# Relative attention that weights the input rows instead of value projections, with Wv and Wout folded into one matrix

**Profile.** The page is one execution under the profiler, slowest core; times in us unless marked ns, Lnnn a source line. Parts: engine busy times, 40 slices in busy tenths (PEclk is TensorE's granted clock), DMA queues, the critical chain, the costliest instruction groups (busy, mean ns, idle before and its releaser), DMA issues. The chain is left out here.

```text
span 2199.0 us, 33888 instructions; the slowest of 8 cores (2189.8 to 2199.0 us)
## 1 busy us (share of the span) xinstructions
PE 1935.3 (88%) x12162; PEld 1205.3 (55%) x12162; DVE 1521.8 (69%) x3184; ACT 1023.7 (47%) x1537; POOL 791.0 (36%) x985
## 2 busy tenths in 40 slices
PE   5899879999999999996739999999969999568778
PEld 5788732233333333232629888888857777432256
DVE  5887789999999999991734445444447775367543
ACT  3454537777777777775712222222132231027620
POOL 4357874323321121200442424334345552057220
PEclk9999989999999999998959999999969999669979
DMA  4013643323211212103640300100020000253200
GB/s 129 1 63 122 179 133 98 83 59 83 68 45 51 63 35 59 40 21 100 216 151 1 92 23 23 45 22 30 10 91 24 29 20 11 64 156 110 65 24 10
DMA packets 113641, 145.67 MB, mean 66 GB/s; under 512 B 19268, under 2 KB 88132, under 8 KB 112838
## 3 DMA queue, kind: packets, MB, share of 16 engines
q1 hardware_dynamic: 96946, 106.00, 16.4%
q0 software_dynamic: 15456, 36.46, 5.5%
q10 hardware_dynamic: 1076, 1.06, 0.2%
HBM read 94.15 MB, written 49.03 MB: 65 GB/s over the span
## 5 line engine op out<-in xcount | busy, mean ns | idle before, releaser
L1387 ACT ACTIVATE f_fa_probs<-f_fa_score 128x1024 f32<-128x1024 f32 x576 | 562.2, 1023 | 185.2 <-PE f_fa_score L1535 182.5
L1432 DVE TENSOR_REDUCE f_ready_pm<-f_fa_ring 128x1 f32<-128x512 f32 x980 | 611.3, 683 | 17.1 <-PE f_fa_ring L1508 12.6
L1550 PE MATMUL f_fa_acc<-f_fa_probs,f_fa_va 128*32 128x512 f32 (+1 forms) x2112 | 255.3, 555 | 2.4 <-ACT f_fa_probs L1387 1.1
L1535 PE MATMUL f_fa_score<-f_fa_qs,f_fa_ks 64*128 64x512 bf16 (+1 forms) x1408 | 195.4, 380 | 0.5 <-issue 0.5
L1508 PE MATMUL f_fa_ring<-f_fa_ks,f_fa_qs 64*128 64x512 bf16 x704 | 178.7, 395 | 17.0 <-DMA f_fa_qs<-ffn_qk 11.1
L1508 PEld LDWEIGHTS f_fa_ring<-f_fa_ks,f_fa_qs 64*128 64x128 bf16 x704 | 50.9, 93 | 206.4 <-DVE f_ready_pm L1432 127.7
L1289 POOL CAST f_fa_pair<-f_fa_mx 128x16 bf16<-128x16 f32 (+1 forms) x38 | 7.4, 195 | 379.1 <-DVE f_fa_mx L1440 379.1
L2126 POOL TENSOR_TENSOR fe_hl<-fe_v,fe_hh 128x384 fp32r<-128x384 f32 x88 | 88.9, 1016 | 102.0 <-ACT fe_hh L2181 101.7
L1535 PE MATMUL f_fa_score<-f_ready_qs,f_ready_ks 64*128 64x512 bf16 (+1 forms) x896 | 122.4, 384 | 1.4 <-issue 1.0
L2224 DVE SCALAR_TENSOR_TENSOR fe_acc<-fe_ex,fe_row,fe_acc 128x256 f32<-128x256 f32 x132 | 63.9, 484 | 84.2 <-PE fe_ex L2313 81.1
L3019 POOL TENSOR_TENSOR ra_prod<-ra_q 128x1024 f32<-128x1024 f32 x32 | 72.9, 2277 | 101.6 <-ACT ra_q L3061 101.1
(11 more groups left out here) (483 smaller groups left out, 4718.9 us busy)
## 6 DMA issues: line engine op xcount, KB each, us to landing
ffn_qk<-fr_parts SPq DMA_DIRECT2D x96, 128.0 KB, 2.3
f_fa_raw<-w POOLq DMA_DIRECT2D x20, 512.0 KB, 4.1
fe_row<-sorted_rows SPq DMA_DIRECT2D x10, 780.0 KB, 5.7
f_fa_ks<-ffn_qk SPq DMA_DIRECT2D x52, 128.0 KB, 2.8
f_fa_qs<-ffn_qk SPq DMA_DIRECT2D x72, 64.0 KB
fr_x<-x SPq DMA_DIRECT2D x8, 512.0 KB, 6.7
after_linear<-fr_x SPq DMA_DIRECT2D x8, 512.0 KB, 3.3
ffn_src<-fr_src SPq DMA_DIRECT2D x8, 512.0 KB, 3.5
```

The lines of the kernel that those rows point to most:

```text
L1387: nc.scalar.activation(probs[n % 4][:, :, :], score[n % 2][:, :, :], ACT.Exp, scale=SCALE).then_inc(exp_done, 1)
L1432: nc.vector.tensor_reduce(pm[:, j % 2, j // 4, j // 2 % 2:j // 2 % 2 + 1], bank(x)[:, :], AX.X, ALU.max).then_inc(ring_read, 1)
L1535: mm = nc.tensor.matmul(score[n % 2][:, h], ks[u % NB][rows, part, k * P:(k + 1) * P], qs[u % NB][rows, part, queries], start=part == 0, s ...
L1550: mm = nc.tensor.matmul(acc[32 * s:32 * s + 32, :], va[u % NB][:, k, h, :], probs[n % 4][:, h, at:at + HQ], start=k == 0, stop=k == KT - 1)
```

**Starting point.**

- median of 3 runs: 2203.51 us
- profiled execution: 2200.91 us, span 2199.0 us on the slowest core
- busy, whole span: PE 88%, DVE 69%, ACT 47%, POOL 36%
- relative attention: about 1603 to 1900 us of the span
- round of a middle tile: 30.42 us

**Task.**

```python
mu = jnp.mean(x, axis=-1, keepdims=True)
var = jnp.mean((x - mu) ** 2, axis=-1, keepdims=True)
h = (x - mu) * jax.lax.rsqrt(var + 1e-05) * gamma + beta
pe = _sinusoid_pe(I, D, x.dtype)[::-1]
q = (h @ Wq).reshape(I, B, H, F)
k = (h @ Wq).reshape(I, B, H, F)
v = (h @ Wv).reshape(I, B, H, F)
r = (pe @ Wr).reshape(I, H, F)
content = jnp.einsum('ibnf,jbnf->ijbn', q + u_bias, k)
pos = jnp.einsum('ibnf,jnf->ijbn', q + v_bias, r)
pos = _left_shift(pos)
attn = jax.nn.softmax((content + pos) / sqrt_d, axis=1)
o = jnp.einsum('ijbn,jbnf->ibnf', attn, v).reshape(I, B, H * F)
return o @ Wout + bout
```

**Change tried.** The weights of the softmax are applied to the rows of h itself (256 wide) instead of the values (128 wide for a head). The product of Wv and Wout for each head is computed once, in the first round, as 16 matmuls of unsplit operands into one PSUM bank pair, and split into high and low parts. The weighted rows of the 8 heads (2048 columns) are transposed in two halves and multiplied by the folded matrix. ScalarE puts the rows of the other three batches into PSUM and scales the rows of the first batch; VectorE adds the other three. The rows h have three buffers instead of one and the transposed rows two instead of three. GpSimd scales the rows of the next tile behind the product of the second batch, no longer at the end of a round.

```diff
@@ scalar @@
+            def take_rows(j):
+
+                act.wait_ge(h_ready, 2 * (j + 1))
+                if j:
+                    act.wait_ge(mixed, j * 3 * H)
+                else:
+                    act.wait_ge(fold_lo, B)
+                nc.scalar.copy(h_ps[:, 0:(B - 1) * C], flat(h[:, j % NH, 1:B])).then_inc(h_taken, 1)
+
+            def first_rows(j, half):
+
+                act.wait_ge(soft_chain, (j + 1) * SOFT)
+                if j:
+                    act.wait_ge(o_turned, 2 * j - 1 + half)
+                for n in range(4 * half, 4 * half + 4):
+                    nc.scalar.activation(g[:, n], h[:, j % NH, 0], ACT.Copy, scale=sc[:, 0, n:n + 1]).then_inc(first_mixed, 1)
+
+            def folded_high(i):
+                act.wait_ge(fold_made, i + 1)
+                nc.scalar.copy(flat(wvo_hi[:, 4 * i:4 * i + 4]), h_ps[:, :]).then_inc(fold_hi, 1)
...
             def step(j, b, known):
+                if b == 0 and j == -3:
+                    high()
+                if b == 0 and known(j - 1):
+                    take_rows(j - 1)
                 if known(j):
                     take_query(j, b)
+                if b in (1, 2) and known(j - 1):
+                    first_rows(j - 1, b - 1)
+                if j == 0:
+                    folded_high(b)
...
                 if b == 0:
                     if known(j - 1):
                         exponentials(j - 1)
-                if b == 1:
                     if known(j - 2):
-                        turned_result(j - 2)
+                        turned_result(j - 2, 1)
...
+                if b == 3 and known(j - 1):
+                    turned_result(j - 1, 0)
@@ gpsimd @@
+                if b == 1 and j > 0 and known(j + 1):
+                    scale(j + 1)
                 if b == 1 and measured_item(j) is not None:
                     power(measured_item(j))
 
-                if b == 3 and known(j + 2) and j > -2:
-                    scale(j + 2)
@@ vector @@
-            def mix(j, k):
-
-                dve.wait_ge(v_made, j * B + k + 1)
-                if k:
-                    dve.wait_ge(mixed, (j * B + k) * H)
-                elif j:
-                    dve.wait_ge(o_turned, j)
-                for n in range(H):
-                    f, p1 = slice(n * FE, (n + 1) * FE), sc[:, k, n:n + 1]
-                    if k == 0:
-                        ins = nc.vector.tensor_scalar(o[:, f], v_ps[:, f], p1, None, ALU.mult)
-                    else:
-                        ins = nc.vector.scalar_tensor_tensor(out=o[:, f], in0=v_ps[:, f], scalar=p1, in1=o[:, f],
-                                                             op0=ALU.mult, op1=ALU.add)
-                    ins.then_inc(mixed, 1)
+            def mix(j, half):
+
+                dve.wait_ge(first_mixed, j * H + 4 * (half + 1))
+                dve.wait_ge(h_taken, j + 1)
+                for k in range(1, B):
+                    if k > 1:
+                        dve.wait_ge(mixed, j * 3 * H + half * 12 + (k - 1) * 4)
+                    for n in range(4 * half, 4 * half + 4):
+                        nc.vector.scalar_tensor_tensor(out=g[:, n], in0=h_ps[:, (k - 1) * C:k * C], scalar=sc[:, k, n:n + 1], in1=g[:, n],
+                                                       op0=ALU.mult, op1=ALU.add).then_inc(mixed, 1)
@@ tensor @@
-            def value(j, b):
-                if j or b:
-
-                    pe.wait_ge(mixed, (j * B + b) * H)
-                project(j, b, v_ps, wv_hi, wv_lo, v_made)
+            def fold(i):
+
+                if i:
+                    pe.wait_ge(fold_lo, i)
+                else:
+                    pe.wait_ge(raw_in[0], 16)
+                    pe.wait_ge(raw_in[1], 16)
+                for x in range(4):
+                    n, c = divmod(4 * i + x, CH)
+                    mm = nc.tensor.matmul(h_ps[:, x * C:(x + 1) * C], wvt[:, n, c * P:(c + 1) * P], wout[:, n, :], start=True, stop=True)
+                mm.then_inc(fold_made, 1)
...
+            def turn_result(j, half):
+
+                pe.wait_ge(mixed, j * 3 * H + (half + 1) * 12)
                 pe.wait_ge(hT_lo_ready, min(j + 3, NJ))
-                if j:
-                    pe.wait_ge(oT_lo_ready, j)
-                for n in range(H):
-                    mm = nc.tensor.transpose(tp[:, n * P:(n + 1) * P], o[:, n * FE:(n + 1) * FE], ident[:, :])
+                if j or half:
+                    pe.wait_ge(oT_lo_ready, 2 * j + half)
+                for m in range(H):
+                    n, c = divmod(half * H + m, CH)
+                    mm = nc.tensor.transpose(tp[:, m * P:(m + 1) * P], g[:, n, c * P:(c + 1) * P], ident[:, :])
                 mm.then_inc(o_turned, 1)
...
-                for n in range(H):
-                    mm = three(out_ps, (oT_hi[:, n], oT_lo[:, n]), (wo_hi[:, n], wo_lo[:, n]), n == 0, n == H - 1)
+                for m in range(GC):
+                    mm = three(out_ps, (oT_hi[:, m], oT_lo[:, m]), (wvo_hi[:, m], wvo_lo[:, m]), m == 0, m == GC - 1)
                 mm.then_inc(out_made, 1)
...
             def step(j, b, known):
-                if value_of(j, b) == (0, 0):
-                    pe.wait_ge(split_lo, 2)
-                if value_of(j, b):
-                    value(*value_of(j, b))
-                if b == 1 and known(j - 2):
-                    turn_result(j - 2)
                 if known(j):
                     if b == 0:
                         pe.wait_ge(hT_lo_ready, j + 1)
                         pe.wait_ge(split_lo, 1)
                     query(j, b)
-                if b == 0 and j == 0:
-                    position_columns()
+                if b == 0:
+                    if j == 0:
+                        position_columns()
+                    if known(j - 2):
+                        turn_result(j - 2, 1)
+                if j == 0:
+                    fold(b)
...
+                if b == 3:
+                    if known(j):
+                        turn_positions(j)
+                    if known(j - 1):
+                        turn_result(j - 1, 0)
```

More of the change, by code:

```diff
@@ L2862, in relative_attention @@
     FW = H * FE
-    E, NT = 9, 3
+    E, NT, NH = 9, 2, 3
+    GC = CH * H
     SCALE = 1.0 / C ** 0.5
@@ L2871, in relative_attention @@
         nmean, shift, nhalf = sb("nmean", [P, K4]), sb("shift", [P, K4]), sb("nhalf", [P, K4])
-        h1, h = sb("h1", [P, B, C]), sb("h", [P, B, C])
+        h1, h = sb("h1", [P, B, C]), sb("h", [P, NH, B, C])
         ident, gamma, beta, bout = ready["ident"], ready["gamma"], ready["beta"], ready["bout"]
         wq_hi, wq_lo = sb("wq_hi", [P, CH, FW], F32R), sb("wq_lo", [P, CH, FW], F32R)
-        wv_hi, wv_lo = sb("wv_hi", [P, CH, FW], F32R), sb("wv_lo", [P, CH, FW], F32R)
-        wo_hi, wo_lo = sb("wo_hi", [P, H, C], F32R), sb("wo_lo", [P, H, C], F32R)
-        raw = [ready["raw0"], sb("raw1", [P, 2 * FW])]
+        wvo_hi, wvo_lo = sb("wvo_hi", [P, GC, C], F32R), sb("wvo_lo", [P, GC, C], F32R)
+        oT_hi, oT_lo = sb("oT_hi", [P, GC, P], F32R), sb("oT_lo", [P, GC, P], F32R)
         wr, wqt = ready["wr"], sb("wqt", [P, H, C])
@@ L2885, in relative_attention @@
         hT_hi, hT_lo = sb("hT_hi", [P, NT, CH, G], F32R), sb("hT_lo", [P, NT, CH, G], F32R)
-        q, o = sb("q", [P, 2, B, FW]), sb("o", [P, FW])
+        q = sb("q", [P, 2, B, FW])
+        raw = [ready["raw0"][:, :]] + [q[:, 1, 2 * n:2 * n + 2].rearrange("p b f -> p (b f)") for n in range(2)]
+        g = wr[:, :, :].rearrange("p c f -> p (c f)").rearrange("p (h c) -> p h c", h=H)
         prod = [sb(f"prod{i}", [P, FW]) for i in range(B)]
@@ L2890, in relative_attention @@
         mx = sb("mx", [P, H])
-        oT_hi, oT_lo = sb("oT_hi", [P, H, P], F32R), sb("oT_lo", [P, H, P], F32R)
         tp = ps("tp", [P, 1024])
-        v_ps, q_ps = ps("values", [P, FW]), ps("queries", [P, FW])
+        h_ps, q_ps = ps("rows", [P, B * C]), ps("queries", [P, FW])
         posT_ps, last_ps = ps("terms", [P, G]), ps("last", [P, G])
@@ L2905, in relative_attention @@
         h_ready, turned, hT_hi_ready, hT_lo_ready = sem("h_ready"), sem("turned"), sem("hT_hi_ready"), sem("hT_lo_ready")
-        q_made, q_ready, v_made, mixed = sem("q_made"), sem("q_ready"), sem("v_made"), sem("mixed")
+        q_made, q_ready, first_mixed, mixed = sem("q_made"), sem("q_ready"), sem("first_mixed"), sem("mixed")
+        h_taken, fold_made, fold_hi, fold_lo = sem("h_taken"), sem("fold_made"), sem("fold_hi"), sem("fold_lo")
         posT_made, posT_ready, pos_made = sem("posT_made"), sem("posT_ready"), sem("pos_made")
@@ L2932, in turned_tile @@
             return j + 1 if b == 2 and 0 <= j < NJ - 1 else 0 if (j, b) == (-2, 3) else None
-        def value_of(j, b):
-            n = j * B + b - B - 1
-            return divmod(n, B) if 0 <= n < NJ * B else None
         def flat(a):
             return a.rearrange("p a b -> p (a b)")
-        raws = [(w["b_wq"], wq_hi, wq_lo), (w["b_wv"], wv_hi, wv_lo), (w["b_wout"], wo_hi, wo_lo)]
```

(118 more changed lines are left out.)

**Predicted.** TensorE bounds a middle round (30.42 us); after the change VectorE would, at 27.3 us. Seven rounds save 22 us, the tail 6, the start costs 3: 25 us less, so 2178 us, range 2164 to 2194.

**After the run.** Faster: a run takes 0.78% less time than it did.

The changed kernel takes 2189.41 us where the one before takes 2205.61 us in the same comparison: ratio 0.9922, 95% interval 0.99 to 0.9944. That is 16 us less, against the 25 us of the forecast's sum. The profiled execution takes 2189.41 us with a span of 2187.4 us on the slowest core (2199.0 us before).

A forecast was written before the change was run, and what follows sets the result against it.

The forecast's parts named there:

- the forecast's sum: Whole kernel: 22 us less in seven rounds, 6 us less at the end, 3 us more at the start; 25 us less.
- seven rounds: Rounds of the relative attention, each counted as 3.1 us shorter, 22 us less together.
- TensorE's work falls and it stops being the bound: Middle round: TensorE's work falls from 29.3 to about 21.7 us, so it no longer sets the round.
- VectorE's load of 24.8 us: Middle round: 22.3 us of VectorE work, plus 1.3 for longer mixes and 1.2 for the second low part.
- A middle round of 27.3 us: Round now set by VectorE: 24.8 us of its work plus 2.5 us of waits, 3.1 us less than before.
- 2.5 us of waits: Middle round: unhidden waits for the exponential, ScalarE's scaling of the first rows behind its query copy, and the round-end transpose.
- The first tile, +3 us forecast: Start: two weight splits go, sixteen full-precision fold matmuls with handoffs enter the first round; 3 us more.
- The tail, 6 us less: End: the 41.76 us tail loses its values and becomes a serial chain of about 36 us.
- The way to a slower kernel: Serial ScalarE-VectorE-TensorE loop, query copies behind scaling, clock falling: 32 us rounds, slow fold, about 2220 us; chance of slower 0.08.

**Why the prediction was right in direction and range, and where its sum failed.**

**Direction and range: right.** 2178 us was forecast, 2164 to 2194; the kernel takes 2189.41 us, 0.9922 of the time before (0.99 to 0.9944). About two thirds of the forecast gain came (16.2 of 25 us). That it came to so much is partly luck: the sum took seven rounds as alike, four of them gained nothing, and the other three, with less work in them, gained more than it had (5.8, 6.7 and 3.2 us where 3.1 was counted).

**TensorE's work falls and it stops being the bound: right.** The forecast was 21.7 us of TensorE time per round, counted from the matmuls that go and come. A round at full clock without a long wait (with the order on VectorE changed, as told below) shows 22.0 us busy, where it was 29.30 us before.

**VectorE's load of 24.8 us: the mixes right, the sum near by luck.** Twelve mixes of 256 elements take 4.96 us, 0.41 us each, where 0.40 was counted. VectorE is busy 25.3 us in a slow round and 24.3 us in one of 27.1 us, but the same operations in another order take 22.5 us. Most of the difference is in small operations that run long beside GpSimd: in the slow round the addition of bout takes 1.88 instead of 0.42 us, and the last scaling of the softmax weights 1.30 instead of 0.19. The 22.30 us of before, from which the forecast counted, held two such (1.42 and 1.24 us, where the same operations took 0.19 us elsewhere). So 24.8 us was no floor: rounds of 24.4 us followed.

**A middle round of 27.3 us, 24.8 us of VectorE's work and 2.5 us of waits: the step that failed.** All of these waits were VectorE's; TensorE was looked at only for the amount of its work. On two of eight cores the round is 27.1 us, near the forecast, but with a wait of TensorE (1.32 us) that the forecast did not have. On six it is 30.6 us in the four middle rounds, so these gained nothing against 30.42 us before. This is the main cause of the missing gain. VectorE's addition of the output stands behind the second half of the mixes, and TensorE may not write the next position terms until it is done. Before the change TensorE had value matmuls to do meanwhile and came 3.8 us after the addition's end. TensorE stands still 4.35 us, the granted clock falls from 1.00 to 0.50, the result's transposes take 1.97 instead of 1.09 us, and VectorE then waits 2.65 us for them. With the addition and the low part of the transposed rows put ahead of those mixes, and no work taken away, the same rounds take 24.4 us at a clock of 1.00, and the kernel takes 2169.98 us (0.9836 of before, 0.9811 to 0.9861).

The 6.2 us between 30.6 and 24.4 us split as follows. Holding the clock up with idle matmuls, the wait for the addition kept, brought the round to 28.6 us: 2.0 us are the clock. From there to the 27.1 us of the two lucky cores it is 1.5 us, and the addition of bout takes 1.95 us in the one and 0.42 us in the other; that this is the reason is argued from the match and was not tried alone. The remaining 2.7 us went when the order was changed. They are not taken apart: the wait of 1.32 us went, and the clock of the round rose from 0.94 to 1.00. With only the addition put first, the rounds took 27.0 to 28.3 us: the wait moved from the position terms to the result's transposes, 2.62 us where the clock fell behind it.

The long addition of bout falls into GpSimd's product of two queries, which ran from 1768.66 to 1771.00 us on core 1, while the addition ran from 1769.40 to 1771.28 us. The Trainium skill says in "SBUF — State Buffer", section "SBUF: two separate sides", that a VectorE operation with two SBUF inputs and a GpSimd operation that reads SBUF exclude each other for a whole instruction. The trace agrees: the addition of bout has both inputs in SBUF and ends just behind the product. The addition after it has one input in PSUM, but it starts behind the product, so its 0.42 us test nothing.

**The rounds beside them: better than forecast.** The round before the four has no output to compute yet and no wait for the addition, and took 25.15 us instead of 30.93. In the one behind them the wait was 0.89 us and the clock 1.00, and it took 24.42 us instead of 31.11. The last queries took 18.96 us instead of 22.11. So the seven rounds still gave 14.5 us of the 22.

**The first tile, +3 us forecast: mis-sized.** From the first weight cast to the first query copy of the second tile it is 8.0 us longer. The sum had seen the sixteen full-precision fold matmuls and priced them too low: they took 10.8 us of busy time (3.65, 1.89, 3.38 and 1.89), in a stretch whose granted clock was 0.88. With the operands cut to bf16 the first tile (from its first query copy to that of the second) took 24.5 to 26.2 us on seven cores instead of about 31, so about 5 of the 8 us are these passes. The other 3 us were not taken apart; the handoffs of the fold are a candidate, with a wait of TensorE of 2.71 us among them.

**The tail, 6 us less: right.** From the last query copy to the last addition it fell from 41.34 to 34.63 us, 6.7 us.

**The way to a slower kernel** was named as a serial loop through ScalarE, VectorE and TensorE with a falling clock. Its mechanism appeared in the four middle rounds, but through the order on VectorE and not through query copies behind the scaling: VectorE waited 1.41 us for the first scaled rows in a slow round and 0.16 us once TensorE's wait was gone. It had a chance of 0.08 as a whole; as a partial loss it should have weighed in the likeliest case.

**What to carry to other kernels.**

When a change takes an engine off the bound, read not only how much work it keeps but what it now waits for. Work that is taken away may have covered a wait. A small operation that frees a bank for TensorE belongs ahead of a long one on the same queue: here that order alone took the kernel from 2189 to 2170 us. An idle gap on TensorE can cost more than its length: behind gaps of 4.35 and 2.62 us the granted clock was 0.50 here, and behind the first of them, holding it at 1.00 was worth 2.0 us a round. The busy time of VectorE is no fixed load either, as it held up to 2.6 us of operations drawn out beside GpSimd. Compare the rounds of one core, and the same round across cores, before believing a mean. A cheap test is to move the freeing operation and leave the work as it is.

**What the runs showed that was not expected.**

The same program has two steady patterns of the same round, side by side in one execution: 27.10 us on cores 4 and 6, with a TensorE wait of 1.32 us and a clock of 1.00 behind it (0.94 over the round), and 30.6 us on the six others, with 4.35 us and 0.50 (0.89 over the round). Each renews itself from round to round. The Trainium skill describes in "TensorE: Matmul & The Clock Gate", section "What's actually happening", a half-rate state of 1.2 GHz behind idle time and a full one of 2.4 GHz; the traces agree with the two levels (0.50 and 1.00 of full speed). What first sends a core into one pattern or the other was not tried.

The gain of single rounds did not always reach the whole: the idle matmuls shortened most of the four middle rounds by 2 us, 6 to 8 us in sum on the six cores that had been slow, and the time of the slowest core by about 2 us, inside the intervals. The eight cores of one execution ended up to 20 us apart (2165.0 to 2184.6 us in that run), which hides such differences.
